# Three shared-expert tiles inside the last attention steps, PSUM banks dealt anew, and half-row products done for two tiles at once

## What was changed

Tiles 0, 1 and half of tile 2's `up` are woven into the last seven steps of the walk on all engines, with waits on the last readers of the PSUM banks and buffers that they reuse; the banks are dealt anew so that those tiles use banks that are free by then. In all tiles, the `up` is cut into full rows (the eight products over 128 rows) and half rows. The two half-row products of an even tile and those of the next, odd tile now stand together: they end the sums of the even tile and begin those of the odd one. The order on TensorE per two tiles becomes full rows of n, half rows of n and n + 1, `down` of n - 1, full rows of n + 1, `down` of n. The function `down` and the functions of the other engines keep their bodies; they were only moved ahead of the walk.

```diff
--- before.py
+++ after.py
...
-        banks = [tok_bank, pool_bank, lat_bank, turn_bank, q_bank, max_bank, s_bank, ctx_bank]
+        banks = [tok_bank, pool_bank, lat_bank, s_bank, q_bank, max_bank, ctx_bank, turn_bank]
...
             sp.wait_ge(s["q_hi"], NU * B)
+            sp.wait_ge(s["max_done"], NU * B)
...
+                if it == B + 12:
+                    inner_los(0, 0)
+                if it == B + 14:
+                    inner_los(1, 1)
...
+                if it == B + 11:
+                    silus(0, 0)
+                if it == B + 12:
+                    inner_his(0, 0)
+                    silus(1, 1)
+                if it == B + 13:
+                    inner_his(1, 1)
...
+                if it == B + 11:
+                    inners(0, 0)
+                if it == B + 13:
+                    inners(1, 1)
+                if it == B + 14:
+                    accumulate(0, 0, E, 0)
...
-            inners(0, 0)
-            for n in range(NG):
+            gate_part(0)
+            for n in range(1, NG):
                 inners(n + 1, (n + 1) % 2)
                 accumulate(n, n, E, n % 2)
                 gate_part(n)
...
+            def wait_all(*readers):
+                for name, count in readers:
+                    pe.wait_ge(s[name], count)
+            def tile_of(n):
+                return (n, E) if n < NG else ((n - NG) // E, (n - NG) % E)
+            def full_row(n, first, opens):
+                g, e = tile_of(n)
+                z = z2T[:, TB * g:TB * g + TB, :, :]
+                cols = slice(e * I, (e + 1) * I)
+                hi, lo, read, each, done = ((w3_hi, w3_lo, "inner_done", 2, "h3_psum") if first else
+                                            (w1_hi, w1_lo, "silu_done", 1, "h1_psum"))
+                h = banks[first + n % 2][:, 0:TB * P]
+                if opens and n >= 2:
+                    pe.wait_ge(s[read], each * (n - 1))
+                mm(h, hi[:, 0, cols], z[:, :, 0, :], start=opens, stop=False)
+                mm(h, hi[:, 1, cols], z[:, :, 1, :], start=False, stop=False)
+                mm(h, hi[:, 2, cols], z[:, :, 2, :], start=False, stop=False)
+                last = mm(h, lo[:, 0, cols], z[:, :, 0, :], start=False, stop=not opens)
+                if not opens:
+                    last.then_inc(s[done], 1)
+            def full_rows(n, opens):
+                full_row(n, 0, opens)
+                full_row(n, 2, opens)
+            def half_rows(n, opens):
+                g, e = tile_of(n)
+                z = z2T[:, TB * g:TB * g + TB, :, :]
+                cols = slice(e * I, (e + 1) * I)
+                h1, h3 = (banks[first + n % 2][:, 0:TB * P] for first in (0, 2))
+                k = n if n < NG else NG + g
+                if opens and n >= 2:
+                    pe.wait_ge(s["silu_done"], n - 1)
+                    pe.wait_ge(s["inner_done"], 2 * (n - 1))
+                pe.wait_ge(s[f"zd_in{k % 3}"], 16 * (k // 3 + 1))
+                a = mm(h1, w1_lo[0:R, 1, cols], z[0:R, :, 1, :], start=opens, stop=not opens)
+                b = mm(h3, w3_lo[R:128, 1, cols], zd[R:128, k % 3, :], start=opens, stop=not opens)
+                if not opens:
+                    a.then_inc(s["h1_psum"], 1)
+                    b.then_inc(s["h3_psum"], 1)
...
+                if it == B + 8:
+                    wait_all(("score_done", B), ("maxT_copied", B), ("lat_lo", B), ("z2T_copied", TB),
+                             ("ffn_hi", 7), ("ffn_lo", 5))
+                    full_row(0, 0, True)
+                if it == B + 9:
+                    full_row(0, 2, True)
+                if it == B + 10:
+                    wait_all(("h_copied", B), ("exp_done", NU * B), ("z2T_copied", 3 * TB))
+                    half_rows(0, False)
+                    half_rows(1, True)
+                if it == B + 11:
+                    full_row(1, 0, False)
+                if it == B + 12:
+                    full_row(1, 2, False)
+                if it == B + 13:
+                    wait_all(("q_lo", NU * B), ("max_done", NU * B), ("val_done", B), ("ctxT_copied", B))
+                    down(0, E, 0)
+                if it == B + 14:
+                    full_row(2, 0, True)
...
-            def shared_pair(q, last=False):
-                up(2 * q + 1, 2 * q + 1, E, 1)
-                down(2 * q, E, 0)
-                up(2 * q + 2, 0 if last else 2 * q + 2, 0 if last else E, 0)
-                down(2 * q + 1, E, 1)
-            def experts(g, last=False):
-                for e in range(E):
-                    n = NG + E * g + e
-                    if e < E - 1:
-                        up(n + 1, g, e + 1, 1 - e % 2)
-                    elif not last:
-                        up(n + 1, g + 1, 0, 0)
-                    down(n, e, e % 2)
-            up(0, 0, E, 0)
-            shared_pair(0)
-            for q in range(1, NG // 2):
-                shared_pair(q, last=(q == NG // 2 - 1))
-            for g in range(NG):
-                experts(g, last=(g == NG - 1))
+            wait_all(("logits_copied", B), ("res_done", B), ("z2T_copied", B))
+            full_row(2, 2, True)
+            for n in range(2, NE * NG, 2):
+                if n > 2:
+                    full_rows(n, True)
+                half_rows(n, False)
+                half_rows(n + 1, True)
+                down(n - 1, tile_of(n - 1)[1], 1)
+                full_rows(n + 1, False)
+                down(n, tile_of(n)[1], 0)
+            down(NE * NG - 1, E - 1, 1)
```

More of the change, by code:

```diff
@@ L468, in second_lo, with inner_los @@
                                        ALU.subtract).then_inc(s["z2_done"], 1)
+            def inner_los(n, half_):
+                for m in range(2):
+                    pool.wait_ge(s["inner_hi_done"], 2 * n + m + 1)
+                    if n >= 2 and m == 0:
+                        pool.wait_ge(s["y_psum"], n - 1)
+                    part = slice(m * HALF, (m + 1) * HALF)
+                    pool.tensor_tensor(inner_lo[:, half_, part], inner[:, half_, part], inner_hi[:, half_, part],
+                                       ALU.subtract).then_inc(s["inner_lo_done"], 1)
             def step(it):
@@ L496, in _ @@
                     pool.wait_ge(s["ranks_started"], started)
[L498 to L509, removed]
+            for n in range(2, NE * NG):
                 inner_los(n, n % 2)
@@ L647, in copy_z2T, with silus, inner_his @@
                                    ACT.Copy).then_inc(s["z2T_copied"], 1)
+            def silus(n, half_):
+                act.wait_ge(s["h1_psum"], n + 1)
+                if n >= 2:
+                    act.wait_ge(s["inner_done"], 2 * (n - 1))
+                act.activation(silu[:, half_, :], banks[half_][:, 0:TB * P], ACT.Silu,
+                               scale=power[:, W1:W1 + 1]).then_inc(s["silu_done"], 1)
+            def inner_his(n, half_):
+                for m in range(2):
+                    act.wait_ge(s["inner_done"], 2 * n + m + 1)
+                    if n >= 2 and m == 0:
+                        act.wait_ge(s["y_psum"], n - 1)
+                    part = slice(m * HALF, (m + 1) * HALF)
+                    act.activation(inner_hi[:, half_, part], inner[:, half_, part],
+                                   ACT.Copy).then_inc(s["inner_hi_done"], 1)
             def step(it):
@@ L949, in gate_logits, with inners, accumulate @@
                                       AX.X, ALU.add).then_inc(s["logits_copied"], 1)
+            def inners(n, half_):
+                dve.wait_ge(s["silu_done"], n + 1)
+                dve.wait_ge(s["h3_psum"], n + 1)
+                for m in range(2):
+                    part = slice(m * HALF, (m + 1) * HALF)
+                    dve.scalar_tensor_tensor(inner[:, half_, part], banks[2 + half_][:, part], inner_scale[:],
+                                             silu[:, half_, part], ALU.mult, ALU.mult).then_inc(s["inner_done"], 1)
+            def accumulate(n, g, e, half_):
+                dve.wait_ge(s["y_psum"], n + 1)
+                if n >= 1:
+                    dve.wait_ge(s["acc_done"], n)
+                for b in range(TB):
+                    y = banks[4 + 2 * half_ + b // 2][0:P, (b % 2) * 256:(b % 2) * 256 + D]
+                    r = res[:, TB * g + b, :]
+                    weight = down_scale[0:P, :] if e == E else choice[:, TB * g + b, e:e + 1]
+                    ins = dve.scalar_tensor_tensor(r, y, weight, r, ALU.mult, ALU.add)
+                ins.then_inc(s["acc_done"], 1)
             def step(it):
@@ L991, in step @@
                     split_lo(LO_SPLITS[it])
-            walk(step)
[L996 to L1015, removed]
+                if it == B + 11:
[4 more added lines that the diff above has]
+                    accumulate(0, 0, E, 0)
+            walk(step)
             steps = [0]
@@ new lines, in down @@
+            def down(n, e, half_):
+                if n >= 2:
+                    pe.wait_ge(s["acc_done"], n - 1)
```

(9 more changed lines are left out.)

## The program it belongs to

```python
z = layernorm(h)                                   # h: residual after attention
weights, indices = gate(z, gate_weight, gate_bias) # top 2 of 8 experts, in 2 of 4 groups
cw = zeros((T, E)).at[arange(T)[:, None], indices].add(weights)
h1 = einsum('td,eid->tei', z, w1)                  # D = 192, I = 128
h3 = einsum('td,eid->tei', z, w3)
y  = einsum('tei,edi,te->td', silu(h1) * h3, w2, cw)
shared = silu(z @ sw1.T) * (z @ sw3.T) @ sw2.T     # one expert that every token passes
out = h + y + shared
```

## Baseline

| what | value |
|---|---|
| median of three runs | 1090.65 us |
| the profiled execution's own time | 1086.71 us |
| its span | 1084.9 us |
| PE busy | 999.0 us (92%) |
| DVE busy | 807.7 us (74%) |
| ACT busy | 695.5 us (64%) |
| POOL busy | 570.6 us (53%) |
| silu of one tile, ACT, mean | 683 ns |
| product with h3, DVE, each half of a tile, mean | 477 ns |
| high part, ACT, each half, mean | 415 ns |
| low part, POOL, each half, mean | 669 ns |

### Its profile

How to read it: one execution, slowest core, us unless ns; L and a number is a source line. 1 busy time by engine, 2 the same in 40 slices (tenths; PEclk the granted TensorE clock), 3 DMA queues, 4 the chain that set the end, 5 groups by cost and what they waited for, 6 DMA issues and landing times.

```text
span 1084.9 us, 27300 instructions
## 1 busy us (share of the span) xinstructions
PE 999.0 (92%) x8608; PEld 681.4 (63%) x8608; DVE 807.7 (74%) x2549; ACT 695.5 (64%) x1722; POOL 570.6 (53%) x964
## 2 busy tenths in 40 slices
PE   2568999999999999999997899999999999999991
PEld 2456777777777777777764445555555555555551
DVE  5468888888888888888885598777777777777772
ACT  0168888988889889989996444444444444444440
POOL 2475776776676677676743334443444434444340
PEclk9979999999999999999999799999999999999996
DMA  7245555555555555555532010000000000000000
GB/s 244 83 119 139 146 147 147 149 153 148 147 154 150 150 150 151 154 143 149 135 85 60 13 21 8 16 19 19 18 18 18 18 20 20 20 19 20 20 17 17
DMA packets 87277, 92.84 MB, mean 86 GB/s; under 512 B 32640, under 2 KB 78304, under 8 KB 86880
## 3 DMA queue, kind: packets, MB, share of 16 engines
q1 hardware_dynamic: 87136, 91.10, 31.4%
HBM read 43.79 MB, written 6.24 MB: 46 GB/s over the span
## 4 chain that ended last, share of the span: by engine, by line
PE 76%; DVE 7%; SPq 5%; DMA 4%; issue 3%; ACT 3%; POOL 0%; ACTq 0%; DVEq 0%; POOLq 0%
PE tok_b L1096 14%; PE s_bank L1096 10%; PE pool_b L1096 10%; PE max_b L1096 8%; PE lat_b_ L1096 7%; PE turn_b L1096 7%; PE q_bank L1096 6%; PE ctx_b L1243 5%; PE ctx_b L1096 3%; DMA q_b<-max_hlT 2%; SPq L307 2%; DVE res L1014 2%; PE pool_b L1141 2%; PE turn_b L1254 1%; SPq L315 1%
## 5 line engine op out<-in xcount | busy, mean ns | idle before, releaser
L506 POOL TENSOR_TENSOR q_b<-q_b,q_a 128x254 f16<-128x254 f32 x288 | 186.5, 669 | 274.4 <-ACT q_a L702 274.4
L702 ACT ACTIVATE q_a<-q_b 128x254 f16<-128x254 f32 x288 | 115.7, 415 | 143.4 <-DVE q_b L1002 143.4
L886 DVE TENSOR_REDUCE row_max<-max_b 127x4 f32<-127x508 f32 x192 | 130.4, 679 | 54.9 <-PE max_b L1096 54.4
L1096 PE MATMUL tok_b<-w_tok_s,xT 96*128 96x192 f32 (+1 forms) x512 | 122.4, 367 | 28.7 <-DMA xT<-in_x_t 25.8
L613 ACT ACTIVATE stage<-s_bank,exp_scale 127x508 f32<-127x508 f32 x192 | 129.8, 676 | 6.7 <-PE s_bank L1096 5.3
L1096 PEld LDWEIGHTS tok_b<-w_tok_s,xT 96*128 96x128 f32 (+1 forms) x512 | 88.4, 206 | 42.5 <-issue 26.3
L1002 DVE SCALAR_TENSOR_TENSOR q_b<-lat_b_,inner_scale,q_a 128x254 f32<-128x254 f32 x144 | 62.7, 477 | 57.0 <-PE lat_b_ L1096 56.7
L1002 DVE SCALAR_TENSOR_TENSOR q_b<-turn_b,inner_scale,q_a 128x254 f32<-128x254 f32 x144 | 62.7, 477 | 54.8 <-PE turn_b L1096 54.6
L386 POOL TENSOR_TENSOR wins<-wins,win_e 127x768 f32<-127x768 f32 x64 | 94.6, 1478 | 11.4 <-issue 10.4
L879 DVE TENSOR_TENSOR q_lows<-q_bank,q_pair 128x254 f16<-128x254 f32 x192 | 79.8, 416 | 12.4 <-ACT q_pair L593 9.7
L1096 PE MATMUL s_bank<-q_a,lat_a 128*127 128x508 f16 x192 | 78.1, 407 | 10.7 <-DMA q_b<-max_hlT 5.3
(11 more groups left out here) (185 smaller groups left out, 3034.4 us busy)
## 6 DMA issues: line engine op xcount, KB each, us to landing
wins<-in_x SPq DMA_DIRECT2D x64, 384.0 KB, 3.4
q_a<-q_pair SPq DMA_DIRECT2D x256, 95.2 KB, 2.2
xT<-in_x_t SPq DMA_DIRECT2D x64, 192.0 KB, 3.1
q_b<-q_lows SPq DMA_DIRECT2D x128, 95.2 KB, 2.2
out<-res SPq DMA_DIRECT2D x16, 381.0 KB
z2T<-in_w SPq DMA_DIRECT2D x2, 1728.0 KB, 8.7
q_pair<-z2T SPq DMA_DIRECT2D x32, 63.5 KB, 2.3
score<-score SPq DMA_DIRECT2D x64, 1.0 KB
```

The lines of the kernel that those rows point to most:

```text
L506: pool.tensor_tensor(inner_lo[:, half_, part], inner[:, half_, part], inner_hi[:, half_, part], ALU.subtract).then_inc(s["inner_lo_done"], 1)
L702: act.activation(inner_hi[:, half_, part], inner[:, half_, part], ACT.Copy).then_inc(s["inner_hi_done"], 1)
L886: dve.tensor_reduce(row_max[:, n % 2, :].rearrange("p (a q) -> p q a", a=2)[:, 2 * u:2 * u + 2, :], max_bank[0:P, 0:UW].rearrange("p (q a ...
L1096: return pe.matmul(out_, lhsT, rhs, start=start, stop=stop)
```

## On the chip

New time over old: 0.9873, so faster.

The changed kernel takes 1076.75 us (median of six runs, 1074.91 to 1077.6); the kernel before took 1090.3 us in six runs beside it (1086.5 to 1091.5). The ratio is 0.9873, with a 95% interval of 0.9854 to 0.9892: 13.6 us less. The profiled execution took 1077.6 us, its span is 1075.8 us.

A forecast was written before the change was run, and what follows sets the result against it. The prediction took TensorE to bound the 128 routed tiles and VectorE the shared tiles. Savings of 11 us in the routed tiles and 6 us at the walk's end summed to 17 us: 1073.5 us, between 1066 and 1084.

The forecast's parts named there:

- The routed tiles: In the 128 routed tiles on TensorE, one change between 128 and 64 rows per two tiles instead of two saves 11 us.
- The shared tiles: In the shared stage VectorE is busy 9.76 of 10 us, so shorter products give nothing; what counts is its early start.
- The walk's end: Most of the first tiles' 7.8 us of up and down moves into TensorE's gaps there, delaying logits somewhat: 6 us saved.
- The strongest way to the other side: In routed tiles, late h1 makes down wait 0.5 us per pair, half rows gain nothing: 1116 us; slower given 0.07.

## Review

### Why the prediction was right

**The main cause is the pairing of the half rows.** TensorE bounds the routed tiles, and each time that it goes from products over 128 rows (full rows) to products over 64 rows (half rows) and back, the next product starts 0.31 us after the one ahead on the way there, and 0.30 to 0.32 us on the way back, instead of 0.22. Two tiles held two such changes and now hold one: they take 6.125 us instead of 6.298, which makes 10.9 us over the 126 tiles that were compared, of 13.6 us in all. With the pairing, the new banks and order, but no tile inside the walk, the kernel still took 0.9913 of the time before; with the pairing alone undone it lost everything (1091.68 us, 1.0037 of the time before), and two tiles took 6.376 us. The Trainium skill (TensorEngine Tiling (Array Packing), Key Properties) says that changing the tiling mode drains TensorE; the trace is in line with it, and gives the size. The weights of the first product of either shape are loaded only as that product starts, after 0.42 to 0.43 us without a load, while those of the second pair of half rows are loaded during the first pair.

**The routed tiles, forecast 11 us, measured 10.9 us.** The step was: 0.2 us less per two tiles, 12.8 us over 64 of them if the second pair follows at 0.22 us, and 1.8 us off in case its weights came late. They came in time: the second pair follows at 0.23 us. The saving is still only 0.173 us, because of what I had not counted on the other side of the change: behind the half rows now stands a narrow product of `down`, and the one after it starts 0.14 us later instead of 0.08. So the mechanism was right, and that the number fits to 0.1 us is luck.

**The shared tiles, forecast nothing, measured nothing clear.** VectorE is the limit there, with 9.76 of 10 us busy in the same window before and after. From the first piece of the gate, which VectorE computes between these tiles, to the first routed tile it took 51.3 us before and 51.6 us after, and 52.2 us with the pairing undone. So an earlier start of that stretch comes through nearly whole, and shorter products do not.

**The walk's end, forecast 6 us, measured 3 to 4 us: this is the term that was mis-sized.** The step was that most of the 7.8 us of the first tiles moves into gaps of TensorE and that the chain of logits is delayed "somewhat". Counted from the walk's last scores, the first piece of the gate starts 3.25 us earlier than before, and 3.9 us earlier than in the kernel with paired half rows but no tile in the walk. The time between the last gate product on TensorE and it shrank from 10.4 to 1.7 us, 8.6 us less; but the last gate product itself came 5.4 us later, at 18.14 instead of 12.76 us. The distances of the gate products show where: 2.5 us more in the step where ScalarE changes its table, where TensorE waited 2.57 us; 1.8 us more in the last step, where tile 0's `down` stands ahead of the last gate product (it took 1.94 us at a granted clock of 0.57; in the routed tiles a `down` takes 0.99 us); 1.7 us more in the first two steps that hold full rows, which ran at spaced starts of 0.42 us while the granted clock was 0.50 (1.2 GHz); and 0.5 us less in the two steps between. By one execution each, the 1.7 us belong to the clock rather than to the moved work: in the kernel with the pairing undone the same two steps held the same work at a clock of 1.00, and from the last scores to their end took 5.9 us, against 8.1 us here and 6.5 us before.

I had looked at the time that TensorE stood idle in those steps. But they are a ring of TensorE, ScalarE and VectorE, in which each waits for the one before, and every engine took on extra work in order, ahead of what the next step waits for: VectorE's products of the first tile wait for its silu, and the logits stand behind them. The table load is the clearest part: it took 1.28 us in the kernel before too, but there it fell while TensorE was beginning the first tile, and delayed nothing: behind it ScalarE still waited 0.68 us for that tile's h1 (timeline of ACT before).

```profile
603.67 1.28 ACT L691 ACT_TABLE_LOAD   x1
605.63 0.69 ACT L691 ACTIVATE q_a<-tok_b,power 128x508 f32<-128x508 f32 x1 [0.68 <-PE tok_b L1096]
```

With the table loaded earlier, in a gap of ScalarE, TensorE's wait was 1.15 us instead of 2.57; whether the total fell too is not settled. The Trainium skill (ScalarE: Activation LUTs, What ACT_TABLE_LOAD costs) gives about 1283 ns for the load and about 1380 ns of drain on top. The trace's 1.28 us agrees with the first; the second doesn't show in it, where the silu starts 0.01 us after the load.

**The strongest way to the other side didn't come about.** It was that `down` waits 0.5 us in each two tiles for silu, product and the two parts, and the kernel takes 1116 us. The even tile's h1 does end only with the half rows, and silu starts late: VectorE waited 86.0 us in all for it between 620 and 1050 us. But the even tile's `down` starts 3.3 us behind its half rows (806.60 against 803.29 us), with another `down` and eight full rows between: from 670 to 1050 us the trace lists no wait of TensorE, and its period is the sum of its own distances.

The range, 1066 to 1084 us, held the time; the sum was 3 us too fast, and those 3 us are the walk's end.

### What to carry to other kernels

Where one engine bounds a stage with busy rows throughout, compare start-to-start distances at every change of shape: here it was 0.1 us over the usual distance, twice per tile, and with half of these changes gone the kernel took 1% less. Products over fewer rows belong side by side, even of two different tiles, when the sums can stay open in PSUM meanwhile. Work that is moved into gaps of a chain that goes round several engines is paid for in the order of each queue: look at what it stands ahead of, and move one-time costs such as a table load into a real gap of their own engine. Of the last, the runs show the shorter wait (1.42 us less) and not yet a shorter kernel.

### What the runs showed of the hardware

A change from half rows back to full height costs more when a narrow product follows: 0.30 to 0.32 us to its start and 0.14 us to the next one, where narrow products otherwise follow each other at 0.08 us; a wide product starts after 0.32 us, and the one behind it at nearly the usual distance, 0.23 instead of 0.22 us. That is why the kernel with each tile's half rows behind its own full rows, so ahead of `down`, took 6.376 us for two tiles, more than the 6.298 us of the kernel before, in which they stood between wide products.

The granted clock at the walk's end differed between executions with the same work up to there. In the four us behind the start of the last scores it was 0.74 before, 0.50 in the changed kernel and 1.00 in the kernel with the pairing undone (in this order; the columns are the window in us, its length, the busy us and count of PE, PEld, DVE, ACT and POOL, the clock, DMA share and GB/s):

```profile
589.43:593.43 4.00, 2.95 (x25) 1.41 (x24) 0.27 (x2) 2.42 (x5) 0.62 (x2) 0.74 0.00 0
594.15:598.15 4.00, 3.30 (x27) 1.77 (x26) 0.00 (x0) 2.42 (x5) 0.14 (x1) 0.50 0.00 0
590.99:594.99 4.00, 3.00 (x28) 1.44 (x28) 0.80 (x3) 2.42 (x5) 0.64 (x2) 1.00 0.04 8
```

It was 0.50 as well in the kernel with nothing in the walk and in the one with the table loaded early. So one profile doesn't fix the clock of such a stretch, and it matters for the comparison there: from the last scores to the second gate product, with the same tile products between, it took 5.9 us in the execution at 1.00 and 8.0 to 8.1 us in the two that began at 0.50. TensorE's wait for the table load, the silu and the products behind it was 2.57 us in the changed kernel, at a clock of 1.00, and 2.58 us with the pairing undone, at 0.91.
